# Graph attention on one core: an attention visit's distances move to PSUM, its sums share one bank, and additions and sums change places in the step

**Profile.** One profiled execution on the slowest core, in us unless ns is written; L12 is line 12 of the kernel. 1 busy time (PEld: TensorE's weight loads), 2 busy tenths in 40 slices (PEclk: granted clock), 3 DMA queues, 4 the chain that ended last, 5 costly groups with the idle time before them and its releaser, 6 DMA issues.

```text
span 4207.4 us, 82560 instructions
## 1 busy us (share of the span) xinstructions
PE 2752.9 (65%) x17143; PEld 2352.2 (56%) x17144; DVE 2502.0 (59%) x7378; ACT 1916.7 (46%) x3847; POOL 3051.3 (73%) x3145
## 2 busy tenths in 40 slices
PE   4776767776576777767757677677765555555555
PEld 3665656565565665656546566565654544444444
DVE  7776666666566666666656677776763223232323
ACT  2676566565465666556645566675652000000000
POOL 6777777776577777777567777777754777777776
PEclk7899888898789989889988799898986566566656
DMA  4222222222122222222222232323221222222221
GB/s 100 53 53 57 54 57 54 57 54 53 41 55 54 57 54 57 54 57 54 46 49 55 54 84 52 84 53 84 52 61 39 52 52 56 53 56 52 56 52 47
DMA packets 124080, 238.08 MB, mean 57 GB/s; under 512 B 51710, under 2 KB 69739, under 8 KB 123956
## 3 DMA queue, kind: packets, MB, share of 16 engines
q0 software_dynamic: 100352, 211.74, 21.7%
q10 hardware_dynamic: 22908, 23.85, 1.8%
q1 hardware_dynamic: 696, 1.20, 0.1%
HBM read 216.77 MB, written 19.81 MB: 56 GB/s over the span
## 4 chain that ended last, share of the span: by engine, by line
POOL 55%; issue 24%; PE 6%; DMA 5%; DVE 4%; DVEq 2%; ACT 2%; SPq 1%; ACTq 0%; POOLq 0%
POOL ring L316 55%; PE bank L559 3%; DMA ring<-xtab,idx_gat 3%; DMA ring<-gtab,idx_rel 1%; PE bank L553 1%; ACT pe_w L402 1%; PE bank L547 1%; DVEq L863 1%; SPq L280 1%; DVE acc L848 1%; PE bank L612 1%; DMA gtab<-gmsg 1%; ACT gmsg L441 1%; DVE lmask L839 1%; DVE dist L833 0%
## 5 line engine op out<-in xcount | busy, mean ns | idle before, releaser
L316 POOL DMA_INDIRECT ring<-xtab,idx_gat x2352 | 2291.4, 974 | 795.1 <-issue 668.0
L559 PE MATMUL bank<-ring,pe_w 128*128 x7104 | 1118.9, 306 | 362.8 <-issue 251.6
L559 PEld LDWEIGHTS bank<-ring,pe_w 128*128 128x128 f32 x7104 | 967.0, 211 | 519.6 <-issue 515.7
L316 POOL DMA_INDIRECT ring<-gtab,idx_rel x784 | 745.5, 951 | 322.0 <-issue 219.6
L547 PE MATMUL bank<-ident,lmask 128*128 128x128 f32 x3552 | 619.9, 301 | 432.9 <-DVE lmask L839 426.3
L390 ACT ACTIVATE relu<-bank,ad 128x512 f32<-128x512 f32 x888 | 610.2, 687 | 599.6 <-PE bank L547 590.1
L559 PE MATMUL bank<-ring,lmask 128*128 x2368 | 512.4, 396 | 468.7 <-DVE lmask L1051 468.7
L559 PEld LDWEIGHTS bank<-ring,lmask 128*128 128x128 f32 x2368 | 460.9, 295 | 520.5 <-issue 519.6
L402 ACT COPY pe_w<-bank 128x512 f32<-128x512 f32 x888 | 515.5, 581 | 516.2 <-PE bank L553 489.4
L547 PEld LDWEIGHTS bank<-ident,lmask 128*128 128x128 f32 x3552 | 432.4, 153 | 567.6 <-DVE lmask L839 562.7
L839 DVE TENSOR_TENSOR lmask<-ring,dist 128x512 f32<-128x512 f32 x888 | 615.1, 693 | 207.1 <-issue 207.1
(11 more groups left out here) (140 smaller groups left out, 887.5 us busy)
## 6 DMA issues: line engine op xcount, KB each, us to landing
ring<-xtab,idx_gat POOLq DMA_INDIRECT x2352
gtab<-gmsg ACTq DMA_DIRECT2D x25, 512.0 KB, 2.8
ring<-gtab,idx_rel POOLq DMA_INDIRECT x784
xtab<-stage ACTq DMA_DIRECT2D x9, 399.0 KB, 4.4
x_nm<-in_x_dram ACTq DMA_DIRECT2D x2, 768.0 KB, 5.9
out_dram<-x_nm ACTq DMA_DIRECT2D x3, 384.0 KB
xtab<-stage ACTq DMA_DIRECT2D x3, 332.5 KB, 4.1
wr_sb<-in_L_gnn_W_dram ACTq DMA_DIRECT2D x1, 512.0 KB, 8.3
```

Source lines behind the costliest of these rows:

```text
L316: pool.indirect_dma_start(ring[:, g % RING, j, 0:width], None, table, bass.IndirectOffsetOnAxis(idx[:, g, j:j + 1], 0)).then_inc(s_row[g % ...
L559: last = pe.matmul(ps_sum[b][:, 0:width], lhsT=weights[:, b, j, :], rhs=ring_flat[:, bass.ds(slot * (J * RW) + j * RW, width)], start=(j = ...
```

**Timings so far.**

| What | Before |
|---|---|
| Median time (3 runs, 4208.54 to 4214.14) | 4213.99 us |
| Time of the profiled execution | 4209.38 us |
| Its span in the trace | 4207.4 us |
| GpSimd busy | 3051.3 us (73%) |
| TensorE matmuls busy | 2752.9 us (65%) |
| VectorE busy | 2502.0 us (59%) |
| ScalarE busy | 1916.7 us (46%) |
| Mean granted TensorE clock | 0.813 |
| Chain that ended last: GpSimd, line 316 | 55% |
| Chain that ended last: issue | 24% |

**Reference program.**

```python
def _gat_layer(h, src, dst, Ws, Wd, a_s, a_d, bias):
    xs = (h @ Ws).reshape(N, H, C)
    xd = (h @ Wd).reshape(N, H, C)
    alpha_s = jnp.sum(xs * a_s, axis=-1)
    alpha_d = jnp.sum(xd * a_d, axis=-1)
    e = jax.nn.leaky_relu(alpha_s[src] + alpha_d[dst], NEG_SLOPE)
    emax = jax.ops.segment_max(e, dst, num_segments=N)
    ex = jnp.exp(e - emax[dst])
    denom = jax.ops.segment_sum(ex, dst, num_segments=N)
    alpha = ex / (denom[dst] + EPS)
    out = jax.ops.segment_sum(xs[src] * alpha[:, :, None], dst, num_segments=N)
    return out.reshape(N, H * C) + bias
# relational layer
xw = jnp.einsum('ni,rio->rno', h, W)
msg = xw[rel, src] + bias_term[rel]
gate = jax.nn.sigmoid(jnp.sum(msg * gw[rel], axis=-1) + gate_bias[rel, 0])
agg = jax.ops.segment_sum(msg * gate[:, None], dst, num_segments=n_nodes)
node_repr = jax.nn.relu(agg + h @ loop_weight)
```

**Change tried.**

`dist` leaves SBUF for PSUM bank 5, which held every second visit's sums. The sums of all attention visits now go to bank 4, so TensorE waits, before each visit's sums, until VectorE has added the sums of the visit before. VectorE's addition moves from the start of its step to behind the mask subtraction. TensorE's step is turned round, from sums, turn, scores to scores, turn, sums. The relational layer keeps two banks for its sums.

```diff
@@ -98,7 +98,6 @@
         ad4 = sb("ad4", [P, NW])
         nmax = sb("nmax", [P, NW])
         rden = sb("rden", [P, NW])
-        dist = sb("dist", [P, 2, J, W])
         lmask = sb("lmask", [P, 2, J, P])
         relu4 = sb("relu4", [P, 2, GE])
         nz = sb("nz", [P, 2, GE])
@@ -149,7 +148,9 @@
         ps = [ctx.enter_context(nc.psum_tensor(f"bank{i}", [P, 512], F32)) for i in range(8)]
 
 
+
         ps_scores, ps_w, ps_sum, ps_part = ps[0:2], ps[2:4], ps[4:6], ps[6:8]
+        dist = ps[5][:, 0:2 * J * W].rearrange("p (b j n) -> p b j n", b=2, j=J)
 
         s_const = sem("s_const")
         s_wg = sem("s_wg")
@@ -540,6 +541,7 @@
             ends, n_bodies, n_visits, tail = counts(pe)
             pe.sem_inc(s_pt, LAG + 1)
             pe.sem_inc(s_sum, LAG_ADD)
+            pe.sem_inc(s_added, LAG_SUM + 1)
 
             def scores(t, b):
                 pe.wait_ge(s_mask, t)
@@ -553,24 +555,29 @@
                     last = pe.transpose(ps_w[b][:, j * P:(j + 1) * P], pt[:, b, j * P:(j + 1) * P], ident[:])
                 last.then_inc(s_pt, 1)
 
-            def sums(t, b, slot, weights, s_weights, width):
+            def sums(t, b, bank, slot, weights, s_weights, width):
                 pe.wait_ge(s_weights, t)
                 for j in range(J):
-                    last = pe.matmul(ps_sum[b][:, 0:width], lhsT=weights[:, b, j, :],
+                    last = pe.matmul(bank[:, 0:width], lhsT=weights[:, b, j, :],
                                      rhs=ring_flat[:, bass.ds(slot * (J * RW) + j * RW, width)],
                                      start=(j == 0), stop=(j == J - 1))
                 last.then_inc(s_sum, 1)
 
+            def visit_sums(t, k, code):
+
+                pe.wait_ge(s_added, t)
+                sums(t, (k - LAG_SUM) % 2, ps_sum[0], slot_of(pe, code), pe_w, s_pc, AW)
+
             def visits(n, first, code, back=True, more=True):
 
                 for k in range(n):
                     t = pe.snap(first + (k + 1))
-                    if back or k >= LAG_SUM:
-                        sums(t, (k - LAG_SUM) % 2, slot_of(pe, code[k - (0 if back else LAG_SUM)]), pe_w, s_pc, AW)
+                    if more or k < n - 1:
+                        scores(pe.snap(first + (k + 2)), 1 - k % 2)
                     if back or k >= LAG:
                         turn(t, k % 2)
-                    if more or k < n - 1:
-                        scores(pe.snap(first + (k + 2)), 1 - k % 2)
+                    if back or k >= LAG_SUM:
+                        visit_sums(t, k, code[k - (0 if back else LAG_SUM)])
 
             def table_part(l, m):
 
@@ -629,8 +636,7 @@
                 code = code[Q:]
                 for k in range(LAG_SUM):
                     t = pe.snap(base + n_visits + (k + 1))
-                    stand(pe, s_added, l * LAG_SUM + (k + 1))
-                    sums(t, (k - LAG_SUM) % 2, slot_of(pe, code[k]), pe_w, s_pc, AW)
+                    visit_sums(t, k, code[k])
                     if k < LAG:
                         turn(t, k)
                 part(l, PARTS - 1)
@@ -655,7 +661,7 @@
                 with pe.Fori(ends[m - 1] if m else 0, ends[m] if m < PARTS - 1 else n_bodies) as i:
                     code = codes(pe, ENG.PE, i, 0, Q)
                     for k in range(Q):
-                        sums(pe.snap(base + i * Q + (k + 1)), k % 2, slot_of(pe, code[k]), lmask, s_mask, D)
+                        sums(pe.snap(base + i * Q + (k + 1)), k % 2, ps_sum[k % 2], slot_of(pe, code[k]), lmask, s_mask, D)
                 result_part(m)
 
         @block.vector
@@ -842,10 +848,10 @@
                                   ALU.subtract).then_inc(s_mask, 1)
 
             def add(t, k, code):
-                b, k = (k - LAG_ADD) % 2, (k - LAG_ADD) % Q
+                k = (k - LAG_ADD) % Q
                 dve.wait_ge(s_sum, t)
                 s = acc[:, bass.ds(window_of(dve, code) * AW, AW)]
-                return dve.scalar_tensor_tensor(s, s, fade[:, k:k + 1], ps_sum[b][:, 0:AW], ALU.mult, ALU.add)
+                dve.scalar_tensor_tensor(s, s, fade[:, k:k + 1], ps_sum[0][:, 0:AW], ALU.mult, ALU.add).then_inc(s_added, 1)
 
             def keep_max(b, code):
                 dve.tensor_copy(nmax[:, bass.ds(window_of(dve, code), 1)], nmax_new[:, b:b + 1])
@@ -853,10 +859,6 @@
             def step(t, k, old, last, code, ahead, l):
 
                 b, k = k % 2, k % Q
-                if old is not None:
-                    added = add(t, k, old)
-                    if ahead is None:
-                        added.then_inc(s_added, 1)
                 if ahead is not None:
                     mask_dist(1 - b, ahead, l)
                 if last is not None:
@@ -867,6 +869,8 @@
                 dve.drain()
                 if ahead is not None:
                     mask_scores(1 - b, ahead)
+                if old is not None:
+                    add(t, k, old)
 
                 stand(dve, s_relu, t)
                 dve.tensor_tensor_reduce(nz[:, b, :], ps_scores[b][:], relu4[:, b, :], -SLOPE / SHRINK,
@@ -1036,9 +1040,7 @@
                 visits(Q, base + tail, code, l, more=False)
                 for k in range(LAG_ADD):
                     dve.drain()
-                    added = add(base + n_visits + (k + 1), k, code[Q + k])
-                    if k < LAG_SUM - 1:
-                        added.then_inc(s_added, 1)
+                    add(base + n_visits + (k + 1), k, code[Q + k])
                 part(l, PARTS - 1)
 
             base = n_visits * L
```

**Forecast.** The prediction took GpSimd, issuing 2352 attention gathers, to bound the kernel. 25 us of stretching removed less 7 us added made about 20 us faster: 4194 us, 8 times in 10 between 4158 and 4224.

**Effect.** The kernel now needs 0.64% less time.

| What | Before | After |
|---|---|---|
| Median time | 4213.44 us (4208.54 to 4214.14) | 4186.02 us (4182.68 to 4187.37) |
| Time of the profiled execution | 4209.38 us | 4186.21 us |
| Its span | 4207.4 us | 4184.1 us |
| GpSimd busy | 3051.3 us | 2998.1 us |
| VectorE busy | 2502.0 us | 2477.5 us |

The ratio of after to before is 0.9936, with a 95% interval of 0.9919 to 0.9953: 27.4 us, or 0.64%, faster.

What follows compares the result with a forecast made beforehand.

Steps and rivals of the forecast that it cites:

- 80 us of stretching: Attention gathers: 34 ns each over the undisturbed length, times 2352, is the 80 us by which VectorE stretches them.
- The terms added: Subtraction reading PSUM, late visits in three layers: 2 us; additions and sums taking turns at layer ends: 5 us.
- 25 less 7: Whole kernel: 25 us of stretching removed less 7 us of added costs, about 20 us faster.
- The way by which the kernel was to become slower: Catching-up visits: 2.7 us each, comparison holds GpSimd in about 250, single bank delays additions; 4235 us; slower by over 0.2%: 0.16.

**Why the prediction was right in its time, and wrong in two of its terms.**

**The cause of the gain: right.** The prediction held that VectorE's mask subtraction, with both inputs in SBUF, stretches the gathers that GpSimd issues, and that moving one input to PSUM stops it. The change took the kernel from 4213.4 to 4186.0 us. With the distances alone put back in SBUF it took 4207.8 us, so 21.8 us of the 27.4 hang on that one placement; with the old order of the steps and the distances in PSUM it took 4182.9. A mask subtraction that ran while a gather was 0.10 to 0.17 us old stretched it in 338 of 378 cases before the change, in 0 of 303 after it, in 220 of 253 with the distances back in SBUF, and in 0 of 286 with the old order and PSUM. The distance comparison, which reads two inputs from SBUF in every version, went on stretching gathers (15 of 70 before, 78 of 112 after). Whether a gather is stretched goes with which of the two began first: in the kernel before, each of the 338 stretched gathers began at least 0.06 us after the subtraction, and of the 40 others all but one, which took 0.99 us, began before it or at most 0.03 us after it. The Trainium skill, "SBUF — State Buffer", section "Who interferes with whom", says that a VectorE instruction with two SBUF inputs contends with a GpSimd instruction that reads SBUF, and that one with at most one such input, outside the two-port modes, does not. These counts agree with both halves.

**How much stretching would go: wrong.** Of 80 us of stretching, the prediction left about a third to the steps between the parts of a layer (where finished windows are made into a piece of the next table) and expected 20 to 30 us to be removed, because the comparison was to hold GpSimd to VectorE's beat of 2.59 us a visit in the place of the subtraction. GpSimd's busy time fell by 53.2 us. Stretching by VectorE's other operations, most of it in the steps between parts, was 13 us in 28 gathers before, and not a third of 80. Sorting the stretched gathers by the VectorE operation whose end fits theirs, the subtraction's share went from 54.0 us in 346 gathers to nothing, and the comparison's rose only from 1.7 us in 21 gathers to 7.5 us in 84. The comparison lasts 0.29 us against 0.69, and no gather that it held up took over 1.06 us, while 101 gathers held up by the subtraction took 1.08 us or more and held 31 of its 54 us. One of them stands in the timeline of the kernel before:

```profile
607.96 0.69 DVE L839 TENSOR_TENSOR lmask<-ring,dist 128x512 f32<-128x512 f32 x1 [0.24 <-issue]
608.07 1.40 POOL L316 DMA_INDIRECT ring<-xtab,idx_gat  x1 [0.30 <-issue]
```

Such stretching the comparison cannot take over, and the short kind it took over seldom.

**That the gathers bound the kernel wherever the change acts: wrong for the third layer.** The prediction held that VectorE's visits keep up with the gathers, so that their length costs time only at the end of a layer. The first two attention layers became 17.3 and 14.7 us shorter, and their gathers 19.7 and 17.0 us. The third became 10.3 us longer, although its gathers took 16.5 us less as well. There the steps between the parts last 39 to 43 us, against 11 to 13 in the other layers, and they and the visits behind them set the end of the layer. A ring of 20 slots for the gathered rows in place of 14 shows it: it removed the two waits for a free slot that are new in the changed kernel (10.4 and 10.5 us) and left the time at 4186.8 us, with GpSimd's wait for the table of the relational layer longer by 20.8 us. And with the old order of the steps and the distances in PSUM, gathers just as free, the third layer took 1085.5 us against 1084.4 before: there, taking the stretching away gained nothing.

**The terms added: small as forecast, but in another place.** The subtraction was to take up to 0.75 us with an input in PSUM, 2 us in all; it took 0.687 against 0.693. Additions and sums taking turns on one bank were to cost 5 us at the ends of the layers. No run shows that term by itself: GpSimd's waits for the tables at the ends of the three layers grew by 2.4, 2.3 and 6.4 us, and in these lies also that freed gathers are done sooner. What was not foreseen are the 10 us of the third layer. They go with the new order of the steps: the third layer took 1094.7, 1096.9 and 1095.0 us in the three kernels that have it (the changed one, the one with distances in SBUF, the one with 20 slots), and 1084.4, 1085.5 and 1086.1 us in the three that have the old one (the kernel before, the changed one with the old order, the kernel before with 20 slots). Where that comes from can be read at the start of a loop body, every eighth visit, when the engines fetch the numbers of the next visits. Line 872 is VectorE's pass over a visit's scores that makes the new maximum, once a visit; line 848 is the addition, 559 the sums, 547 the scores and 553 the turn. Timeline of the kernel before over such a boundary in the third layer (start us, us, engine, line, operation, idle before and what ended it):

```profile
2548.66 0.66 PE L547 MATMUL bank<-ident,lmask 128*128 128x128 f32 x4 [0.61 <-DVE lmask L839]
...
2551.76 2.08 PE L559 MATMUL bank<-ring,pe_w 128*128 x8 [2.44 <-issue]
...
2552.93 0.75 DVE L872 CUSTOM_DVE_ANT_0 nz<-bank,relu,nmax_old 128x512 f32<-128x512 f32 x1
...
2553.63 1.06 PE L553 MATMUL bank<-ident,pt 128*128 128x128 f32 x4
2554.16 0.35 DVE L848 SCALAR_TENSOR_TENSOR acc<-acc,fade,bank 128x129 f32 x1 [0.47 <-PE bank L559]
...
2555.49 1.15 PE L559 MATMUL bank<-ring,pe_w 128*128 x8 [0.17 <-ACT pe_w L402]
...
2556.44 0.74 DVE L872 CUSTOM_DVE_ANT_0 nz<-bank,relu,nmax_old 128x512 f32<-128x512 f32 x1
```

The same boundary in the kernel after, where the pass over the scores is line 876, the addition line 854, the sums line 561, the scores line 549 and the turn line 555:

```profile
2519.55 0.60 PE L555 MATMUL bank<-ident,pt 128*128 128x128 f32 x4
...
2519.98 1.06 PE L561 MATMUL bank<-ring,pe_w 128*128 x8
...
2523.51 1.12 PE L549 MATMUL bank<-ident,lmask 128*128 128x128 f32 x4 [2.47 <-DVE lmask L845]
2523.63 0.74 DVE L876 CUSTOM_DVE_ANT_0 nz<-bank,relu,nmax_old 128x512 f32<-128x512 f32 x1
...
2524.42 1.06 PE L555 MATMUL bank<-ident,pt 128*128 128x128 f32 x4
...
2525.27 1.73 PE L561 MATMUL bank<-ring,pe_w 128*128 x8
...
2527.23 0.35 DVE L854 SCALAR_TENSOR_TENSOR acc<-acc,fade,bank 128x129 f32 x1 [1.17 <-PE bank L561]
...
2527.49 0.75 DVE L876 CUSTOM_DVE_ANT_0 nz<-bank,relu,nmax_old 128x512 f32<-128x512 f32 x1
```

Before, TensorE comes out of 2.44 us of idleness with the sums, which take 2.08 us for eight matmuls; the addition of that visit waits 0.47 us for them, and VectorE's line 872 goes from 2552.93 to 2556.44, 3.51 us. After, TensorE comes out of 2.47 us with the scores (1.12 us, where the first row of before has 0.66), the turn (1.06 against 0.60) and only then the sums (1.73 against 1.06), at a mean granted clock of 0.55, and the addition, which VectorE must do before its line 876, waits 1.17 us for all of them: 3.86 us from 2523.63 to 2527.49. Away from the steps, eight visits in a row mostly take 23.9 us after and 23.4 to 23.6 us before. From the first step of the third layer to the last, 25 such bodies with two steps among them, from line 872 (876) of the first visit to that of the last, took 654.1, 659.2 and 658.1 us in the kernels with the old order, in the sequence above, and 667.3, 666.9 and 667.3 us in those with the new one: 8 to 13 us more, of which the last step and the visits behind it gave 4 us back in the changed kernel against the one before. That the order is the cause is measured by the layer times; both engines' orders were turned together, so which of the two it is stays open, and that it acts by this boundary is read from the traces and was not tried alone.

**What the total owes to chance.** 20 us were forecast and 27.4 measured, and that they lie so near is luck: the forecast took too little stretching off and too little back. GpSimd was 53.2 us less busy and 30 us more idle, 23 us between the two profiled runs, against 25 less 7. The way by which the kernel was to become slower, with the comparison holding the gathers to a longer visit and the single bank delaying the additions, did not come about. The single bank was not tried alone, but the kernel with one bank and the old order was the fastest of all, at 4182.9 us, with a third layer of 1085.5 us against 1084.4, so no cost of it shows.

**What to carry to other kernels.**

When GpSimd issues gathers back to back, look at how long one takes alone and how long on average, and at which VectorE operation runs when the long ones start; a tensor-tensor operation with both inputs in SBUF is the first suspect, and moving one input to PSUM can free the gathers at almost no cost to VectorE (the subtraction took 687 ns and not 693, the comparison that writes to PSUM 297 and not 289). A time saved on an engine counts only in those stages where that engine sets the end, so divide the span by stages first: here two layers gained 32 us, and a third, bound by other engines, gained nothing from it and lost 10 us to the new order of its steps. And a wait that newly appears on the engine that was freed, such as the one for a ring slot, isn't a loss until making it vanish moves the time.

**What the runs showed of the hardware.**

- A gather that GpSimd issues as an indirect DMA takes 0.94 us when undisturbed, and is held up by a VectorE operation with two SBUF inputs that began before it and still runs about 0.12 us after its start: with the distances in SBUF again, the one at 114.08 us took 1.40 us, 0.46 more, and the subtraction it met ended 0.58 us after its start. Of the gathers that had a mask subtraction with two SBUF inputs running from 0.10 to 0.17 us after their start, 338 of 378 were held up, and of the 40 others all but one, which took 0.99 us, began before the subtraction or at most 0.03 us after it. With one input in PSUM, 0 of 303 were held up.
- A VectorE tensor-tensor operation over 128x512 float32 took as long with one broadcast input in PSUM (687 ns) as with both in SBUF (693 ns).
- After 2.44 us of idleness TensorE's eight matmuls of the sums took 2.08 us against 1.15 some 4 us later. The granted clock was 0.50 in the first stretch and 1.00 in the second, its levels of 1.2 and 2.4 GHz. What it does first after such a pause pays for it, and what waits behind pays as well. The stretches of the kernel before, by start and end, with the busy time of PE, PEld, DVE, ACT and POOL, then the granted clock, DMA share and GB/s:

```profile
2551.80:2553.80 2.00, 2.00 (x9) 2.00 (x10) 1.52 (x4) 0.00 (x0) 1.39 (x3) 0.50 0.15 34
2555.50:2556.60 1.10, 1.10 (x10) 1.10 (x11) 0.87 (x3) 1.08 (x2) 0.80 (x2) 1.00 0.22 54
```
